# The six blocks of an image-text kernel end without GpSimd's drain; one wait on a semaphore is added

## The edit

In `normalise_in` GpSimd gets a wait for its three memsets. In the other five blocks GpSimd's list is unchanged.

```diff
@@ in embed_images, embed_text, normalise_in, mix, project_route and experts
-        block = ctx.enter_context(nc.Block())
+        block = ctx.enter_context(nc.Block(no_gpsimd_drain=True))
@@ normalise_in, GpSimd's list
             pool.memset(xn[HD:HD + 1, 1, :, HALO:], 1.0).then_inc(ones, 1)
             pool.memset(xn[HD:HD + 1, 1, :, 0:HALO], 0.0).then_inc(ones, 1)
+            pool.wait_ge(ones, 3)
```

## What the kernel has to compute

```
x   = patches of img (32 x 196 x 768); layernorm; @ W_proj; layernorm; + pos_embedding; class token ahead
txt = features gathered by token id and variable id from two tables; cumulative sums; 2-layer MLP
h   = concat(x, txt)                         # 32 x 325 tokens x 192
h   = h + mixer(layernorm(h))                # RMS norm, in-projection, causal convolution and
                                             # state-space filter per channel, out-projection
e   = argmax of softmax(layernorm(h) @ Ws + bs)           # one of 8 experts for each token
out = h + p_e * (gelu(z @ W1[e] + b1[e]) @ W2[e] + b2[e])
```

## Baseline

| | before |
|---|---|
| median of 3 runs | 1410.48 us (1410.46 to 1414.09) |
| the profiled execution: its own time | 1408.07 us |
| its span, from the first to the last instruction | 1406.3 us |
| busy: PE, DVE, ACT, POOL | 1166.0, 807.6, 690.2, 389.6 us |
| mean granted TensorE clock | 0.922 of full speed |

### Profiler output for the unedited kernel

One profiled execution on the slowest core, in us unless ns is written; L12 is line 12 of the kernel. 1 busy time (PEld: TensorE's weight loads), 2 busy tenths in 40 slices (PEclk: granted clock), 3 DMA queues, 4 the chain that ended last, 5 costly groups with the idle time before them and its releaser, 6 DMA issues. The chain is left out here.

```text
span 1406.3 us, 38278 instructions
## 1 busy us (share of the span) xinstructions
PE 1166.0 (83%) x11847; PEld 1098.3 (78%) x11847; DVE 807.6 (57%) x2553; ACT 690.2 (49%) x1544; POOL 389.6 (28%) x358
## 2 busy tenths in 40 slices
PE   0398993466579999999999499993799999999996
PEld 0398992244469898898898399983799999999996
DVE  0778976773842633534536368775455555666653
ACT  2265660255652332232233256652567777777774
POOL 6877000001100300201103015555123333333332
PEclk9999996576699998998999899995899999999998
DMA  8766312003410423333233689982111111111110
GB/s 189 178 102 147 98 36 68 23 0 121 209 27 14 92 79 76 69 99 77 64 98 80 185 255 305 296 256 79 33 43 42 45 42 42 45 45 45 45 45 13
DMA packets 166427, 133.83 MB, mean 95 GB/s; under 512 B 77989, under 2 KB 155932, under 8 KB 164704
## 3 DMA queue, kind: packets, MB, share of 16 engines
q1 hardware_dynamic: 152352, 112.22, 29.8%
q0 software_dynamic: 10384, 17.49, 3.9%
q10 hardware_dynamic: 3600, 3.01, 0.7%
HBM read 89.97 MB, written 43.53 MB: 95 GB/s over the span
## 5 line engine op out<-in xcount | busy, mean ns | idle before, releaser
L2125 POOL DMA_INDIRECT out_dram<-ob,oi x89 | 127.2, 1429 | 291.8 <-DVE ob L2179 288.8
L2235 PE MATMUL ph<-zt,wc 64*128 64x128 f32 x3204 | 197.4, 274 | 3.1 <-ACT zt L2137 1.4
L2235 PEld LDWEIGHTS ph<-zt,wc 64*128 64x128 f32 x3204 | 191.6, 189 | 6.9 <-issue 3.6
L2227 PE MATMUL py<-w2c,ht 64*128 64x192 f32 x2136 | 194.1, 327 | 1.5 <-DVE yb L2177 1.5
L1492 PE MATMUL pa<-wi,xn 96*85 (+3 forms) x2048 | 185.6, 246 | 3.0 <-POOL mc L1344 2.8
L1492 PEld LDWEIGHTS pa<-wi,xn 96*85 96x85 f32 (+1 forms) x2048 | 180.2, 155 | 4.4 <-POOL mc L1344 3.1
L2150 ACT ACTIVATE ht<-ph,bc 128x128 f32<-128x128 f32 x534 | 156.9, 371 | 48.5 <-PE ph L2235 48.5
L2227 PEld LDWEIGHTS py<-w2c,ht 64*128 64x128 f32 x2136 | 172.6, 187 | 2.0 <-issue 1.9
L1355 POOL TENSOR_TENSOR bd<-rr,mc 128x656 f32<-128x656 f32 x48 | 61.5, 1282 | 306.9 <-PE pb L1510 187.1
L1366 DVE COPY x<-pa 85x384 f32<-85x384 f32 x100 | 55.3, 553 | 146.0 <-PE pa L1492 146.0
L336 PE MATMUL ps_y<-wg,xt 128*112 128x192 f32 x672 | 124.2, 337 | 13.6 <-DVE yg L426 9.5
(11 more groups left out here) (318 smaller groups left out, 1966.2 us busy)
## 6 DMA issues: line engine op xcount, KB each, us to landing
y<-yd SPq DMA_DIRECT2D x41, 384.0 KB, 4.7
gp<-kd SPq DMA_DIRECT2D x48, 246.0 KB, 2.8
xg<-in_x SPq DMA_DIRECT2D x16, 588.0 KB
xr<-xs SPq DMA_DIRECT2D x89, 98.0 KB, 1.9
yd<-yt SPq DMA_DIRECT2D x56, 144.0 KB, 1.9
hb<-h SPq DMA_DIRECT2D x41, 192.0 KB, 5.6
yd<-yt SPq DMA_DIRECT2D x40, 192.0 KB, 2.1
xg<-in_x SPq DMA_DIRECT2D x48, 112.0 KB
```

The lines of the kernel that those rows point to most:

```text
L2125: pool.indirect_dma_start(out, bass.IndirectOffsetOnAxis(ap=oi[j][:, 0:1], axis=0), ob[j][:], None, bounds_check=bound, oob_is_err=False). ...
L2227: m = pe.matmul(py[h][:], ht[j][r, k, :], w2c[j % 2][r, k, :], start=(k == 0), stop=(k == FC - 1))
L2235: return pe.matmul(ph[c % 4][:, c // 4, :], wc[j][r, f:f + 128], zt[j][r, part, :], start=start, stop=stop, skip_group_check=True)
```

## Expected

TensorE, busy 1166.0 of 1406.3 us, sets the pace over long stretches; in two empty ones only GpSimd's drain is awaited. -6.76 - 7.33 + 0.2 (added semaphore instructions) = -13.9 us, from 1410.48 to 1396.6 us; range 1393.5 to 1404.5.

## Measured

The edit saved 1.0% of the run time.

| | before | after |
|---|---|---|
| median | 1410.82 us (1405.55 to 1414.09, 6 runs) | 1396.37 us (1390.94 to 1398.51, 6 runs) |
| ratio to before | | 0.9897, 95% interval 0.9873 to 0.9921 |
| profiled execution: own time, span | 1408.07, 1406.3 us | 1397.25, 1395.5 us |
| own time less span | 1.77 us | 1.75 us |

The changed kernel is 1.0% faster. Forecast were 1396.6 us and a range of 1393.5 to 1404.5.

A forecast was written before the change was run, and what follows sets the result against it.

The forecast's parts named there:

- The empty stretches: At the ends of `project_route` and `experts` only GpSimd's drain holds the barrier: 6.76 and 7.33 us saved.
- What follows only shifts: After `project_route`'s end, `experts` moves earlier as a whole, so the 6.76 us carry to the end.
- The clock: At the start of `experts` the granted clock's rise shifts along, cost 0; bounds 3.4 us lost, 1.5 us gained.
- The four other ends and the added wait: In the first four blocks GpSimd drains 24 us early or more; removing drains and waiting for memsets costs 0.
- rival 2: The program end's 7.33 us return behind the last instruction, in what the runtime runs: 1403.9 us; chance 0.14.
- rival 3: Work kept from the execution before returns at the program's start, a drain of 20 us; slower, chance 0.10.
- rival 4: At both ends the release or GpSimd's first action waits the same time anyway: 1410.5 us; chance 0.06.
- The price per DMA: GpSimd's long drains take about 82.4 ns for each DMA it issued since its last drain.

The follow-up runs named there:

- the first four experiments: Kernel before without GpSimd's drain in only `embed_images`, only `project_route`, only `experts`, or all blocks but `experts`: ratios 1.0009, 0.9942, 0.9949, 0.9976.
- the further step: Changed kernel, in which the last group but one of full groups in `project_route` no longer waits for its scatters: median 1394.78 us, 0.9917 against the kernel before.

## Afterwards

### Why the prediction was right

*The empty stretches.* Right in place and size: 7.0 us from branch to release became 0.2, and 7.7 us from branch to the span's end became 0.3. Taken alone they gave 0.58% and 0.51%, of 1408.5 us 8.2 us (interval 4.6 to 11.5) and 7.2 us (3.5 to 10.7), for 6.76 and 7.33 forecast.

*What follows only shifts.* Right. From the release to GpSimd's last branch it is 411.7 us before, 411.6 after, and between 410.3 and 412.3 in the first four experiments.

*The clock.* The cost of 0 lay within the bounds. After the change the first matmuls of `experts` start at 990.04 and the granted clock, at 0.50 (1.2 GHz) through TensorE's idle time, is 1.00 from about 995.05, so that the slow stretch is 5.0 us where it was 2.9. Two us more at half speed are about 1 us, 0.07%. That isn't the change's doing as far as the traces tell: over all 13 of them this stretch goes from about 3 to 9.6 us, and it reaches both ends of that with the drain at `project_route`'s end and without it (with it 3.0 in the kernel before and 9.6 with only `embed_images` changed, without it 3.2 in the further step and 9.5 with only `project_route`). The variation of a single execution here, some 3 us of time, is as large as the prediction's bound. The clock in `mix`, which the prediction didn't look at, is the other place where executions differ.

*The four other ends and the added wait.* Right for the first (1.0009). For the other three the reading of the ends is right, none of them waits for GpSimd, but that their removal costs 0 isn't shown: about 3 us in `mix` stay open, as said above. That GpSimd's work in `mix` is `bd` alone leaves out a few short operations ahead of it, and no DMA; the price isn't touched.

*The number.* 1396.6 forecast and 1396.37 measured agree to 0.2 us by luck: the ratio's interval is 11 to 18 us, and the two profiled executions differ by 10.8. What the runs show is the place and size of the two stretches.

*Back behind the span* (rival 2): refuted, own time less span is 1.75 us after and 1.8 us with only the last drain gone.

*One lump* (rival 3): refuted as priced, the drain at the program's start takes 187 ns. But half of its reason is true, as the run of `embed_images` alone shows: the work is kept, across a block and 100 us.

*No change* (rival 4), the rule that a drain waits for the engine to go idle: refuted as the whole story. The Trainium skill's sentence (PSUM — Partial Sum Buffer, "Engine vs sequencer instructions") fits the drains at lines 1038 and 1251, which end with the running operation; by it alone a drain of 5616 ns at line 551 can't be, where GpSimd had not touched a DMA for 100 us.

*The price per DMA.* Here the prediction's account is incomplete, in a way that didn't touch its number. 82.4 ns per DMA is right (72 DMAs 5942 ns, 10 DMAs 872 ns, half the rows 7333 ns), and a little closer still are the 40 ns of a drain with nothing behind it plus 82 ns for each DMA, which gives 5616 for 68, 5944 for 72, 6764 for 82, 7338 for 89 and 860 for 10. But "since its last drain" holds only up to 113 indirect DMAs. Beyond, the next one is 0.8 to 2.0 us late and a part is no longer the drain's to clear. The prediction allowed for this work at the issue of DMAs, but as 82.4 ns on each and not as a lump. In the changed kernel both lumps are hidden: the 50th scatter is in the middle of `project_route`, the 32nd store has four buffers of `ob` to cover 2.0 us.

### What to carry to other kernels

Look for time in which nothing at all runs at a block's end, and list that line's instructions one by one: a drain is busy nowhere and stands in no group. If it is GpSimd's, divide its length by the number of DMAs that GpSimd issued since its last one; here that was 82.4 ns each, up to 113 of them, on the path wherever GpSimd is the last to arrive, and it is saved by waiting for the DMAs' own semaphores instead. Moving such a drain ahead only helps where GpSimd has idle time; before the last group of its own DMAs it has none.

### What was not expected of the hardware

- GpSimd's bookkeeping for its DMAs isn't done while it idles: a drain 100 us after the last of 68 DMAs took the same 5616 ns as one right behind them.
- Without a drain GpSimd is late once 113 indirect DMAs stand uncleared, by 2.0, 1.8 and 0.8 us. By the lengths of the drains behind it 82, 108 and 68 DMAs were cleared there, which in a drain would take 6.8, 8.9 and 5.6 us at 82.4 ns each. In the changed kernel it happens twice.
- With twice the DMAs the last drain was shorter, 5.8 us for 7.3.
- The same matmuls of `mix` take TensorE 371.5 or 374.4 us, by how long the granted clock stays at 0.50, and the block 393.5 or 396.3 us, with the drains all in place (runs of `embed_images` alone and of half the rows).
